# Audio tower kernel: channel-major first weights centred on TensorE, and a reordered start

## The chip, the cores and the metric

The kernel runs on all 8 cores of one Trainium2 chip. Each core works alone on its own stretch of the audio, with no traffic between cores. The metric is device time in microseconds (us) of the slowest core. A core has the engines TensorE (PE; its weight loads are listed as PEld), VectorE (DVE), ScalarE (ACT), GpSimd (POOL) and the issuing engine SyncE (SP). DMAs are issued by SP and by ACT.

## The reference, cut to what matters

The network is a stack of seven strided convolutions, then a projection, an attention layer and a small mixture of experts. Each convolution is followed by a LayerNorm over its 128 channels and a GELU:

```
CONVS = [(128, 10, 5)] + [(128, 3, 2)] * 4 + [(128, 2, 2)] * 2
...
h = x[:, None, :]
for w, g, b, s in zip(conv_ws, ln_gs, ln_bs, strides):
    h = _conv1d(h, w, s)
    h = jnp.swapaxes(h, -2, -1)
    h = _fp32_layernorm(h, g, b)
    h = jnp.swapaxes(h, -2, -1)
    h = jax.nn.gelu(h, approximate=False)
```

The first convolution has one input channel, 10 taps and a stride of 5. A LayerNorm subtracts the mean over output channels; the kernel gets the same by subtracting from the weights their mean over output channels, once ("centring"). With centred weights the variance of the first layer's output at a position is a quadratic form of the 10 samples in its window: window times the Gram matrix of the centred weights times window. So the kernel computes the first layer's scale from the windows and a Gram matrix, ahead of the convolution itself.

## The kernel before, in words

**Work and staging.** A core runs STEPS steps of 4096 positions of the first layer; step n of the deeper layers follows in a software pipeline, all written out in program order for each engine, with semaphores between engines. After the last step come the tail of the deep layers and the token part (projection, attention, experts). What follows concerns only what goes ahead of the steps, some 30 us.

**The start, as a chain.** (1) A first load, `front[:, small]` on SP (L472), brings a mask (80 columns) and the first weights as 10 rows of 128 channels. (2) DVE sums each row, scales the sum and adds it (L804 to L806): the centred weights `w0c`. (3) TensorE turns them to 128 channels by 10 taps (L536); that transpose needs the identity, which comes in `lasting`, second on ACT's queue (L1067). (4) DVE spreads the 10 columns to 80 (L808, `w0x`). (5) TensorE multiplies `w0x` with itself (L539) and DVE masks the result (L813): `gram`. (6) TensorE multiplies the first windows with it (`gram_z(-1)`, L552, eight records for four window blocks) and then those of the next step (`gram_z(0)`, L552 again). (7) DVE multiplies by the turned windows (`gram_q`, L821), sums (L828), takes a reciprocal root in nine small operations (L782 to L790) and scales the turned windows (L838, `XS`). (8) TensorE turns these back (`gram_turn`, L559) and DVE rounds them to a high and a low f16 half (`gram_scale`, L855 and L857, `XHL`). (9) TensorE runs the first layer's products on them (`layer0`, L643 to L646, and L650), ACT the GELUs (L1086), and the second layer's convolution follows (L606). Its statistics (L872), root and scaling on DVE (L888) end the start; the first L888 is used below as the mark of that end.

**Beside the chain.** A second copy of the first weights, `w0_rows`, has a DMA of its own (L484); DVE takes its means (L815, L816), POOL and ACT make f16 halves (POOL L1166, L1172, L1175, L1178, ACT L1071, L1073). The second layer's weights (`wconv`, taps 0 to 2, semaphore `w1_in`) are centred by DVE: `centre_mean` (L938 sum, L939 scaling) stands between `gram_q(-1)` and `gram_rsqrt(-1)` in DVE's order, with a wait for the load ahead of it; `centre` and the rounding (L943 to L948) come after `gram_scale(-1)`.

**Idle matmuls.** `start_busy(name)` (L530) runs some 128x512 f16 matmuls on zeros; START_FILL says how many at each of five places. They keep TensorE at work between the steps of the chain.

**Orders of issue.** SP issues front, `windows_turned` of step -1 (L452), `w0_rows` (L484), `windows` of step 0 (L449), the second layer's weights (L487), `windows_turned` of step 0, and the rest of the weights (L489, L490). ACT issues `windows` of step -1 (L449) and `lasting` (L1067), and then loads its GELU table.

Of the kernel before, what the change touches and what calls it, by code (L numbers as in the profile page):

```python
# [12 lines left out]
ALU = mybir.AluOpType  # L13
AX = mybir.AxisListType
# [4 lines left out]
CH = 128  # L19
# [6 lines left out]
TAPS = [10, 3, 3, 3, 3, 2, 2]  # L26
# [11 lines left out]

FRONT_SIZES = {"mask": XROWS, "w0": CH, "w0_rows": QUAD * CH, "take_high": 1}
FRONT_COLS = sum(FRONT_SIZES.values())  # L40
# [56 lines left out]
REST_HIGH_BEFORE = (2, ("L0", 0))  # L97
START_FILL = {"loads": 6, "expanded": 1, "masked": 2, "roots": 4, "scaled": 3}

# [128 lines left out]
def conv_tower(nc, d, keep):  # L228
# [3 lines left out]
    with ctx:  # L232
        def sb(name, shape, dt=f32):
            return ctx.enter_context(nc.sbuf_tensor(name, shape, dt))
# [4 lines left out]
        def sem(name):  # L239
            return ctx.enter_context(nc.semaphore(name))  # L240

        front = sb("front_constants", [128, FRONT_COLS])
        mask = front[0:XROWS, FRONT["mask"]]
        w0 = front[0:TAPS[0], FRONT["w0"]]
        w0_rows = front[0:SROWS, FRONT["w0_rows"]].rearrange("p (q c) -> p q c", q=QUAD)
        take_high = front[0:SROWS, FRONT["take_high"]]
        W = sb("conv_w", [128, 16, CH])
        Wsum = sb("conv_w_sum", [128, 16])
        w0sum = sb("w0_sum", [TAPS[0], 1])
        w0c = sb("w0_centred", [TAPS[0], CH])  # L250
        row_sum = sb("w0_rows_sum", [SROWS, QUAD])
# [56 lines left out]
        gains_ready = sem("gains_ready")  # L308
        w0_centred = sem("w0_centred")
        w0_turned = sem("w0_turned")  # L310
# [158 lines left out]
        def _(sp):  # L469
            small = slice(0, FRONT["w0"].stop)  # L470
            rows = slice(FRONT["w0_rows"].start, FRONT_COLS)
# [10 lines left out]

            load_turned_on(sp, -1)
            sp.dma_start(front[:, rows], d["front"][:, rows]).then_inc(rows_in, 16)  # L484
# [41 lines left out]
        def _(pe):  # L526
# [6 lines left out]
            start_busy("loads")  # L533
            pe.wait_ge(lasting_in, 16)
            pe.wait_ge(w0_centred, 1)
            nc.tensor.transpose(GB[:, 0:TAPS[0]], w0c[:], ident[0:TAPS[0], 0:TAPS[0]]).then_inc(w0_turned, 1)  # L536
            start_busy("expanded")
# [25 lines left out]
            gram_z(EARLY_GRAM)  # L563
            start_busy("roots")
            gram_turn(-1)
            start_busy("scaled")
# [226 lines left out]
        def _(dve):  # L793
            done = [0]

            def chained(ins):
# [4 lines left out]

            nc.vector.memset(idle[:], 0.0).then_inc(idle_ready, 1)  # L802
            dve.wait_ge(consts_in, 16)
            chained(nc.vector.reduce_sum(w0sum[:], w0, AX.X))  # L804
            chained(nc.vector.tensor_scalar(w0sum[:], w0sum[:], -1.0 / CH, None, ALU.mult))
            nc.vector.tensor_tensor(w0c[:], w0, w0sum[:].to_broadcast([TAPS[0], CH]), ALU.add).then_inc(w0_centred, 1)  # L806
            dve.wait_ge(w0_turned, 1)
            nc.vector.tensor_copy(  # L808
                w0x[:].rearrange("p (j k q) -> p j k q", j=HALF, q=QUAD),
                GB[:, 0:TAPS[0]].unsqueeze(1).unsqueeze(3).to_broadcast([128, HALF, TAPS[0], QUAD]),  # L810
            ).then_inc(w0_expanded, 1)
            dve.wait_ge(w0_turned, 2)
# [139 lines left out]
            rest = slice(REST, 16)  # L952
            gram_q(-1)
            dve.wait_ge(w1_in, 16)
            chained(centre_mean(first))
            gram_rsqrt(-1)
            gram_q(EARLY_GRAM)
            gram_scale(-1)
# [105 lines left out]
        def _(act):  # L1064

            load_windows_on(act, -1)
            act.dma_start(lasting[:], d["lasting"]).then_inc(lasting_in, 16)  # L1067
            act.wait_ge(probe_zero, 1)
# [994 lines left out]
def layout(inputs):  # L2063
# [22 lines left out]
    front[:XROWS, FRONT["mask"]] = chunk[:, None] == chunk[None, :]  # L2086
    front[:TAPS[0], FRONT["w0"]] = w0t

# [48 lines left out]
```

## Time and profile before

| what | us |
|---|---|
| median of the 3 runs shown | 257.63 (257.0 to 259.05) |
| the profiled execution's own time | 258.09 |
| its span, slowest core (cores 1 and 6) | 256.3 |
| spans of the 8 cores | 254.0 to 256.3 |
| PE busy in that span | 233.0 (91%) |
| DVE busy | 204.2 (80%) |
| ACT busy | 164.2 (64%) |
| POOL busy | 141.4 (55%) |

The span is measured from the first to the last instruction of a core; the execution's own time holds 1.8 us more. Matmul ends are modelled, so busy PE does not mean PE at its peak. The records of TensorE's clock tell a level only from their first change on: ahead of it a row shows 1.00 whatever the engine does, and the spacing of equal matmuls has to be read instead.

### The profile page before, as it was taken

How to read it: one execution, taken by the hardware profiler on the slowest of the kernel's cores; microseconds unless marked ns; L12 is line 12 of the kernel's file. 1: busy time of each engine (PE TensorE's matmuls, PEld its weight loads, DVE VectorE, ACT ScalarE, POOL GpSimd, SP SyncE). 2: the span in 40 equal slices, each digit the busy share in tenths (PEclk: the TensorE clock that was granted, in tenths of full speed). 3: DMA queues.
4: the chain of work that ended last, by engine and by line, in shares of the span. 5: the costliest groups of instructions: out<-in, count | busy, mean ns of one | idle time of the engine just before them, and what ended most of it. 6: DMA issues, size and time to landing. Idle time of an engine off the chain costs nothing. (4 is left out here: it accounts for less than half of the span.)

```text
span 256.3 us, 7045 instructions; the slowest of 8 cores (254.0 to 256.3 us)
## 1 busy us (share of the span) xinstructions
PE 233.0 (91%) x2645; PEld 182.1 (71%) x2645; DVE 204.2 (80%) x701; ACT 164.2 (64%) x309; POOL 141.4 (55%) x166
## 2 busy tenths in 40 slices
PE   5989998998899999999998998799898997889994
PEld 1636967987799899889977997464444674746673
DVE  1688689989897888889875998977568968867975
ACT  2117697499478949877895763558165697645440
POOL 3605679569848958786986754393970050003341
PEclk9999999999999999999999999999999999579999
DMA  6601150033024003001700000000000000000001
GB/s 143 192 19 60 38 164 1 28 95 97 18 67 136 0 22 118 0 9 35 207 9 4 4 3 0 0 4 0 0 3 0 0 4 3 3 0 3 0 3 47
DMA packets 8395, 9.84 MB, mean 38 GB/s; under 512 B 1981, under 2 KB 7048, under 8 KB 8360
## 3 DMA queue, kind: packets, MB, share of 16 engines
q1 hardware_dynamic: 8120, 9.15, 13.0%
q8 instruction: 21, 0.34, 0.6%
q10 hardware_dynamic: 240, 0.24, 0.3%
q14 instruction: 14, 0.11, 0.2%
HBM read 7.73 MB, written 0.29 MB: 31 GB/s over the span
## 5 line engine op out<-in xcount | busy, mean ns | idle before, releaser
L444 POOL TENSOR_TENSOR act<-gelu,act 128x512 f16<-128x512 f32 (+2 forms) x91 | 94.8, 1050 | 45.5 <-ACT act L408 34.6
L606 PE MATMUL Y<-conv_w_high,act 128*128 128x128 f16 x1104 | 105.2, 221 | 4.1 <-POOL act L444 3.4
L606 PE MATMUL Y<-conv_w_low,act 128*128 128x128 f16 x552 | 97.1, 220 | 0.0
L606 PEld LDWEIGHTS Y<-conv_w_high,act 128*128 128x128 f16 x1104 | 88.4, 99 | 7.8 <-POOL act L444 5.9
L1086 ACT ACTIVATE gelu<-E,ident_and_gains,gain_scaled 128x512 f32<-128x512 f32 (+2 forms) x91 | 68.4, 758 | 40.0 <-PE E L650 21.5
L606 PEld LDWEIGHTS Y<-conv_w_low,act 128*128 128x128 f16 x552 | 54.6, 99 | 3.6 <-issue 0.3
L408 ACT ACTIVATE act<-gelu 128x512 f16<-128x512 f32 (+2 forms) x81 | 48.8, 610 | 0.8 <-POOL act L436 0.6
L872 DVE BATCH_NORM_STATS2 stats<-Y 128x6 f32<-128x256 f32 x96 | 36.5, 421 | 8.2 <-PE Y L606 7.7
L628 PE MATMUL E<-ident_and_gains,scaled 128*128 128x128 f32 x186 | 28.8, 276 | 3.2 <-DVE scaled L888 2.9
L888 DVE TENSOR_TENSOR scaled<-Y,rsqrt_g 128x512 f32<-128x512 f32 (+3 forms) x49 | 30.6, 659 | 0.8
L2005 POOL TENSOR_TENSOR hidden_low<-hidden,hidden_high 128x384 f16<-128x384 f32 x9 | 8.4, 930 | 34.5 <-ACT hidden_high L1724 34.5
L628 PEld LDWEIGHTS E<-ident_and_gains,scaled 128*128 128x128 f32 x186 | 20.4, 141 | 7.0 <-DVE scaled L888 4.8
L650 PE MATMUL E<-windows_stacked,w_stacked 120*128 120x512 f16 x44 | 17.3, 394 | 2.1 <-ACT gelu L1086 1.9
L656 PE MATMUL Y<-conv_w_high 128*128 128x512 f16 (+1 forms) x64 | 14.7, 369 | 0.0
L1086 ACT ACTIVATE E<-E,ident_and_gains,gain_scaled 128x512 f32<-128x512 f32 (+2 forms) x9 | 5.1, 595 | 11.8 <-PE E L628 11.8
L1724 ACT ACTIVATE hidden_high<-hidden 128x384 f16<-128x384 f32 x9 | 4.7, 522 | 9.6 <-DVE hidden L1920 9.6
L1384 PE MATMUL bank<-conv_w_high 128*128 128x512 f16 x40 | 10.4, 402 | 0.0
L656 PEld LDWEIGHTS Y<-conv_w_high 128*128 128x128 f16 x64 | 6.1, 99 | 5.7 <-issue 0.5
L406 DVE CAST act<-gelu 128x512 f16<-128x512 f32 x10 | 5.2, 521 | 4.7 <-POOL act L436 4.6
L530 PE MATMUL Y<-idle_work 128*128 128x512 f16 x16 | 7.8, 630 | 1.2 <-DVE idle_work L802 1.2
L1995 POOL TENSOR_TENSOR values_and_one<-values_as_they_come,attn_scale 128x576 f32<-128x576 f32 x1 | 1.1, 1147 | 13.4 <-DVE values_normed_halves L1843 13.4
L1929 DVE SCALAR_TENSOR_TENSOR resid<-bank,cw,resid 128x192 f32<-128x192 f32 x24 | 8.3, 411 | 0.1
(421 smaller groups left out, 437.0 us busy)
## 6 DMA issues: line engine op xcount, KB each, us to landing
windows_stacked<-windows_high_low SPq DMA_DIRECT2D x33, 40.0 KB
raw<-in_w SPq DMA_DIRECT2D x6, 192.0 KB, 2.9
raw<-in_w SPq DMA_DIRECT2D x12, 96.0 KB, 2.6
windows_turned<-in_windows_turned SPq DMA_DIRECT2D x6, 160.0 KB, 2.6
raw<-in_w SPq DMA_DIRECT2D x3, 288.0 KB, 4.2
windows<-in_windows SPq DMA_DIRECT2D x5, 160.0 KB, 2.6
conv_w<-in_wconv SPq DMA_DIRECT2D x1, 640.0 KB, 7.9
conv_w<-in_wconv SPq DMA_DIRECT2D x2, 192.0 KB, 6.4
```

The lines of the kernel that those rows point to most:

```text
L408: ins = nc.scalar.activation(dst, src, ACT.Copy)
L444: ins = ops.tensor_tensor(act_cols(layer, 1, col, cols, s), gelu_place(u, n)[:, c:c + cols], act_cols(layer, 0, col, cols, s), ALU.subtract)
L606: last = nc.tensor.matmul(Y[YPAIR[g]][:, n, :], src[:, part, c:c + 255:2], wt_part[:, w + tap, :], start=(k == 0), stop=(k == 3 * taps - 1))
L628: last = nc.tensor.transpose(E[bank_of(u, n)][:, t * 128:t * 128 + 128], T[YPAIR[g]][:, place, :], ident[:])
L650: nc.tensor.matmul(E[bank_of(u, n)][:], W0P[:, c % 4, :], S[:, c // 4, :], start=True, stop=True)\
L656: nc.tensor.matmul(dst, WH[:, 0, :], WH[:, 0:tiles, :].rearrange("p t c -> p (t c)"), start=True, stop=True)
L872: made = nc.vector.bn_stats(stats[:, p, :], pair)
L888: nc.vector.tensor_tensor(T[YPAIR[g]][:, p, :], Y[YPAIR[g]][:, p, :], group_root[g][5][:, p].unsqueeze(2).to_broadcast([128, len(places), ...
L1086: ins = nc.scalar.activation(gelu_place(u, n)[:, c:c + cols], E[bank_of(u, n)][:, c:c + cols], ACT.Gelu, scale=gain_s[:, layer:layer + 1], ...
L1384: nc.tensor.matmul(B[7][:], WH[:, 0, :], WH[:, 0:COLS // CH, :].rearrange("p t c -> p (t c)"), start=True, stop=True)
L1929: ins = v.scalar_tensor_tensor(h0[:, g, :], pair(out_banks(n), g), cw[:, g, e:e + 1], h0[:, g, :], ALU.mult, ALU.add)
L2005: nc.gpsimd.tensor_tensor(UL[:, n, :], U[n % 2][:], UH[:, n, :], ALU.subtract).then_inc(S["hid_low"], 1)
```

## The change

The first load now brings, beside the mask, the first weights already laid out as 128 channels by 80 columns (`w0x`) and a 128x128 centring matrix (identity minus 1/128); it has 288 columns instead of 208. TensorE multiplies the two, DVE copies the 80 columns out of PSUM. DVE's three operations on 10 rows, the transpose and the spreading copy are gone, and with them the first wait for `lasting`; `gram_turn(-1)` now waits for `lasting`. `windows_turned` of step -1 moves from second on SP's queue to second on ACT's, ahead of `lasting`. `centre_mean` of the second layer's weights, with its wait, moves from ahead of `gram_rsqrt(-1)` to behind `gram_q(0)`. The idle matmuls go from 6, 1, 2, 4, 3 to 4, 1, 1, 6, 2.

```
-FRONT_SIZES = {"mask": XROWS, "w0": CH, "w0_rows": QUAD * CH, "take_high": 1}
+FRONT_SIZES = {"mask": XROWS, "w0x": XROWS, "centre": CH, "w0_rows": QUAD * CH, "take_high": 1}
...
-START_FILL = {"loads": 6, "expanded": 1, "masked": 2, "roots": 4, "scaled": 3}
+START_FILL = {"loads": 4, "expanded": 1, "masked": 1, "roots": 6, "scaled": 2}
...
         def _(sp):
-            small = slice(0, FRONT["w0"].stop)
+            small = slice(0, FRONT["centre"].stop)
...
-            load_turned_on(sp, -1)
             sp.dma_start(front[:, rows], d["front"][:, rows]).then_inc(rows_in, 16)
...
             start_busy("loads")
-            pe.wait_ge(lasting_in, 16)
-            pe.wait_ge(w0_centred, 1)
-            nc.tensor.transpose(GB[:, 0:TAPS[0]], w0c[:], ident[0:TAPS[0], 0:TAPS[0]]).then_inc(w0_turned, 1)
+            pe.wait_ge(consts_in, 16)
+            nc.tensor.matmul(GB[:, 0:XROWS], centre_channels, w0x_raw, start=True, stop=True).then_inc(w0_turned, 1)
             start_busy("expanded")
...
             start_busy("roots")
+            pe.wait_ge(lasting_in, 16)
             gram_turn(-1)
             start_busy("scaled")
...
             nc.vector.memset(idle[:], 0.0).then_inc(idle_ready, 1)
+            dve.wait_ge(w0_turned, 1)
+            nc.vector.tensor_copy(w0x[:], GB[:, 0:XROWS]).then_inc(w0_expanded, 1)
             dve.wait_ge(consts_in, 16)
-            chained(nc.vector.reduce_sum(w0sum[:], w0, AX.X))
-            chained(nc.vector.tensor_scalar(w0sum[:], w0sum[:], -1.0 / CH, None, ALU.mult))
-            nc.vector.tensor_tensor(w0c[:], w0, w0sum[:].to_broadcast([TAPS[0], CH]), ALU.add).then_inc(w0_centred, 1)
-            dve.wait_ge(w0_turned, 1)
-            nc.vector.tensor_copy(
-                w0x[:].rearrange("p (j k q) -> p j k q", j=HALF, q=QUAD),
-                GB[:, 0:TAPS[0]].unsqueeze(1).unsqueeze(3).to_broadcast([128, HALF, TAPS[0], QUAD]),
-            ).then_inc(w0_expanded, 1)
...
             gram_q(-1)
+            gram_rsqrt(-1)
+            gram_q(EARLY_GRAM)
             dve.wait_ge(w1_in, 16)
             chained(centre_mean(first))
-            gram_rsqrt(-1)
-            gram_q(EARLY_GRAM)
             gram_scale(-1)
             chained(centre(first))
...
             load_windows_on(act, -1)
+            load_turned_on(act, -1)
             act.dma_start(lasting[:], d["lasting"]).then_inc(lasting_in, 16)
...
-    front[:TAPS[0], FRONT["w0"]] = w0t
+    front[:, FRONT["w0x"]] = w0t.T[:, rows % 40 // 4]
+    front[:, FRONT["centre"]] = np.eye(CH) - 1.0 / CH
```

## Rows read from the trace of the kernel before

**Rows 1.** Timeline of DVE, core 1: start us, us, instruction, [idle before, releaser]

```profile
4.21 0.27 DVE L804 TENSOR_REDUCE w_sum<-front_constants 10x1 f32<-10x128 f32 x1 [3.07 <-DMA front_constants<-in_front]
5.87 0.24 DVE L808 COPY w_expanded<-gram_bank 128x80 f32<-128x80 f32 x1 [0.91 <-PE gram_bank L536]
6.76 0.24 DVE L813 TENSOR_TENSOR gram<-gram_bank,front_constants 80x80 f32<-80x80 f32 x1 [0.64 <-PE gram_bank L539]
...
9.24 0.50 DVE L821 TENSOR_TENSOR gram_bank<-gram_bank,windows_turned 128x320 f32<-128x320 f32 x1 [1.45 <-PE gram_bank L552]
9.65 0.55 DVE L938 TENSOR_REDUCE conv_w_sum<-conv_w 128x3 f32<-128x384 f32 x1
10.23 0.76 DVE L939 TENSOR_SCALAR conv_w_sum<-conv_w_sum 128x3 f32<-128x3 f32 x1
11.02 0.50 DVE L828 TENSOR_REDUCE gram_bank<-gram_bank 128x32 f32<-128x320 f32 x1
13.37 0.49 DVE L838 TENSOR_TENSOR windows_scaled<-windows_turned,gram_bank 128x320 f32<-128x320 f32 x1
15.03 0.69 DVE L855 CAST windows_high_low<-gram_bank 80x512 f16<-80x512 f32 x1 [0.76 <-PE gram_bank L559]
31.26 1.29 DVE L888 TENSOR_TENSOR scaled<-Y,rsqrt_g 128x512 f32<-128x512 f32 x2
```

**Rows 2.** Spans of three cores, first to last instruction

```profile
core 0: 255.4 us, clock 0.960
core 1: 256.3 us, clock 0.980
core 7: 254.0 us, clock 0.959
```

**Rows 3.** Timeline of DVE, core 7: the same marks

```profile
9.69 0.17 DVE L939 TENSOR_SCALAR conv_w_sum<-conv_w_sum 128x3 f32<-128x3 f32 x1
28.76 1.29 DVE L888 TENSOR_TENSOR scaled<-Y,rsqrt_g 128x512 f32<-128x512 f32 x2
```

**Rows 4.** Timeline of DVE, core 0: the same marks

```profile
7.87 0.69 DVE L815 TENSOR_REDUCE w_rows_sum<-front_constants 120x4 f32<-120x512 f32 x1 [1.47 <-DMA front_constants<-in_front]
10.65 0.55 DVE L938 TENSOR_REDUCE conv_w_sum<-conv_w 128x3 f32<-128x384 f32 x1 [1.47 <-DMA conv_w<-in_wconv]
15.99 0.69 DVE L855 CAST windows_high_low<-gram_bank 80x512 f16<-80x512 f32 x1 [0.76 <-PE gram_bank L559]
29.97 1.29 DVE L888 TENSOR_TENSOR scaled<-Y,rsqrt_g 128x512 f32<-128x512 f32 x2
```

**Rows 5.** Timeline of PE, core 1

```profile
7.37 1.83 PE L552 MATMUL gram_bank<-gram,windows 80*128 80x80 f32 x8
8.99 1.91 PE L552 MATMUL Y<-gram,windows 80*128 80x80 f32 x8
10.70 1.91 PE L530 MATMUL Y<-idle_work 128*128 128x512 f16 x4
13.91 1.08 PE L559 MATMUL gram_bank<-ident_and_gains,windows_scaled 128*80 128x128 f32 x4 [1.30 <-DVE windows_scaled L838]
14.78 1.49 PE L530 MATMUL Y<-idle_work 128*128 128x512 f16 x3
16.06 0.63 PE L643 MATMUL E<-windows_high_low,w_first_high 80*128 80x512 f16 x1
16.49 0.63 PE L644 MATMUL E<-windows_high_low,w_first_low 80*128 80x512 f16 x1
```

**Rows 6.** Stretches of core 0: busy us of PE, PEld, DVE, ACT, POOL, then granted clock, DMA

```profile
16.00:18.00 2.00, 2.00 (x6) 0.66 (x5) 1.93 (x4) 0.00 (x0) 0.00 (x0) 0.54 0.00 0
18.00:20.00 2.00, 1.69 (x9) 0.60 (x7) 1.83 (x7) 1.64 (x3) 0.00 (x0) 1.00 0.18 61
```

**Rows 7.** A stretch of core 1, same columns; the last is GB/s

```profile
2.00:4.00 2.00, 1.94 (x5) 0.44 (x3) 0.00 (x0) 1.15 (x2) 0.61 (x2) 1.00 0.88 221
```

**Rows 8.** Timeline of PE, core 0

```profile
8.34 2.00 PE L552 MATMUL Y<-gram,windows 80*128 80x80 f32 x8 [0.76 <-DMA windows<-in_windows]
```

**Rows 9.** Timeline of POOL, core 1, and (last row) core 0

```profile
9.81 1.15 POOL L1172 TENSOR_TENSOR w_first_low<-front_constants,w_rows_high 40x512 f16<-40x512 f32 x1 [0.81 <-ACT w_rows_high L1071]
12.15 1.15 POOL L1178 TENSOR_TENSOR w_stacked<-front_constants,w_rows_high 120x512 f16<-120x512 f32 x1
...
13.12 1.15 POOL L1178 TENSOR_TENSOR w_stacked<-front_constants,w_rows_high 120x512 f16<-120x512 f32 x1
```

**Rows 10.** Timeline of DVE, core 5, and (last row) core 6

```profile
10.26 0.55 DVE L938 TENSOR_REDUCE conv_w_sum<-conv_w 128x3 f32<-128x384 f32 x1 [2.37 <-DMA conv_w<-in_wconv]
...
10.57 0.55 DVE L938 TENSOR_REDUCE conv_w_sum<-conv_w 128x3 f32<-128x384 f32 x1 [1.48 <-DMA conv_w<-in_wconv]
```

**Rows 11.** Timeline of DVE, core 4

```profile
31.25 1.29 DVE L888 TENSOR_TENSOR scaled<-Y,rsqrt_g 128x512 f32<-128x512 f32 x2
```

More of the change, by code:

```diff
@@ L243, in conv_tower @@
         mask = front[0:XROWS, FRONT["mask"]]
-        w0 = front[0:TAPS[0], FRONT["w0"]]
+        w0x_raw, centre_channels = front[:, FRONT["w0x"]], front[:, FRONT["centre"]]
         w0_rows = front[0:SROWS, FRONT["w0_rows"]].rearrange("p (q c) -> p q c", q=QUAD)
@@ L248, in conv_tower @@
         Wsum = sb("conv_w_sum", [128, 16])
-        w0sum = sb("w0_sum", [TAPS[0], 1])
-        w0c = sb("w0_centred", [TAPS[0], CH])
         row_sum = sb("w0_rows_sum", [SROWS, QUAD])
@@ L308, in conv_tower @@
         gains_ready = sem("gains_ready")
-        w0_centred = sem("w0_centred")
         w0_turned = sem("w0_turned")
```

## The prediction

> **What bounds the kernel now.** I read the cores' spans first, then DVE's timeline of the start on each core, then PE's, then the stretches with the granted clock. The spans differ by 2.3 us though all cores run the same program. DVE's timeline says where: the first L888, the end of the start, comes at 31.26 us on core 1, 29.97 on core 0 and 28.76 on core 7 [rows 1, 3, 4], and from there to the end of the span [rows 2] it is 225.0, 225.4 and 225.2 us. So what the start loses or gains arrives at the end nearly whole, and the prediction is the time of the first L888 on the slowest core.
>
> Within the start there are two halves. Up to the first L855 (XHL) it is one chain that hops between DMA, DVE and PE: every row of core 1 has an idle stretch in brackets that names the last hop [rows 1]. From XHL to L888 it is 13.98 us on core 0 (15.99 to 29.97) and 16.23 on core 1 (15.03 to 31.26). The difference is TensorE's clock. On core 0 the record rises to 2.4 GHz within 16 to 18 us [rows 6]; on core 1 two 512-column matmuls are 0.43 us apart at 16 us [rows 5], which is 1.2 GHz, and its clock record's first change comes only when the convolutions have run. On core 0 DVE has no idle gap in that half: 13.98 us is DVE's own work, and a faster PE buys no more than that.
>
> **The change part by part, on core 1.**
>
> *First load.* It grows from 208 to 288 columns, 104 to 144 KB. Core 1 moves 221 GB/s at 2 to 4 us [rows 7], so 40 KB take 0.18 us alone and 0.36 with as much of ACT's queue beside them. I take +0.3 (ends: 0 if the other queue is what ends last, +0.7 if the load stretches with its bytes over the 2 us after issue). The Trainium skill, "DMA: Bandwidth & Descriptors", "Issuing engines are not separate DMA queues", says that DMAs from different issuers run on the same 16 engines and interleave, so that windows_turned on ACT's queue buys no bandwidth; by it the estimate is the 0.36, and the sum 0.06 us worse. No row here separates the two.
>
> *Centring.* Before, L804 to the start of the copy L808 is 1.66 us, in which PE also waits for lasting. Now a matmul of 128x128 by 128x80 stands there. The nearest row is the Gram product, 0.65 us from the copy's end (6.11) to L813 (6.76); I take 0.70 for 128 stationary columns instead of 80 (ends 0.65 and 0.9). Copy to mask stays 0.89. The mask comes at 4.21 + 0.3 + 0.70 + 0.89 = 6.10 instead of 6.76: **−0.66**.
>
> *Idle matmuls ahead of gram_z.* Two after the Gram product become one. gram_z starts 0.61 after L813 [rows 1, 5]; the mask, its semaphore and a weight load need some 0.45: **−0.16** (ends 0 and −0.3). gram_z starts at 6.55, not 7.37. gram_q follows 1.87 later as before, at 8.42. The turned windows must have landed by then: before, gram_q never waited for them. On ACT's queue they have 320 KB to their end, which with as much from SP at 221 GB/s is about 3 us after the first issue plus the latency of the first load; I cost them at nothing, hidden by gram_z.
>
> *centre_mean.* L938 and L939 leave the chain: L821 to L838 was 13.37 − 9.24 = 4.13, and is 0.53 to the sum (the product's own 0.50 and the 0.03 that lie between L939's end and L828) plus the 2.35 from L828 to L838, 2.88: **−1.25**. L838 at 11.30. On cores where L938 waits for its load the wait goes too (1.47 us on core 0 [rows 4], 2.37 on core 5 and 1.48 on core 6 [rows 10]). In its new place the load has until about 12.1, and its latest sum began at 10.65: costed at nothing.
>
> *Six idle matmuls ahead of gram_turn, not four.* The turn could start 0.54 after L838, at 11.84. PE goes on: second gram_z 1.62 after the first, idle ones 1.71 later, six at 0.43 each: 6.55 + 1.62 + 1.71 + 2.56 = 12.44. **+0.60 given back** at 1.2 GHz, nothing if the clock has risen by then. L855 follows the turn by 1.12 as before: XHL at 13.56 instead of 15.03, **−1.47** in sum. DVE's own end is close behind: gram_q(0), sum and scaling fill the 0.76 us that DVE was idle ahead of L855, and L939 is held by POOL (10.23 + 0.76 = 10.99, just as L1172 ends at 10.96 [rows 9]; 0.17 on core 7 without that [rows 3]). POOL's L1178 ends at 13.30; L939 would fall into it and L855 follow at 13.4. The first layer's products also need L1178, and start 0.7 after XHL: no wait.
>
> *Three idle matmuls after the turn become two.* L643 began 0.3 us after its operand was there [rows 1, 5]; this goes, hidden behind DVE if the clock is up.
>
> *The clock.* Before, core 1's PE stood idle 1.30 us ahead of the turn, ran turn and three idle matmuls for 2.15 us and went on to products with 80 rows. Core 0 did the same and rose at that point; core 1 did not. Now six idle matmuls, the turn and two more run without a pause for 4.3 us. I take it that all cores are at 2.4 GHz before or with the first products, so the second half is 13.98 on all: **−2.25** on core 1. About 0.4 of it is lost again, since a late core has 225.0 left where core 0 has 225.4. Core 1: 13.56 + 13.98 + 225.4 = 252.9.
>
> *The slowest core.* It will be one whose loads come late, as core 0: windows of step 0 hold the second gram_z until 8.34 [rows 8]. Then 8.34 + 1.71 + 2.56 + 1.12 = 13.73 for XHL, 27.7 for L888, and 253.1 for the span, 3.2 under 256.3. The profiled execution took 258.09, so 254.9; the median of the runs shown is 0.46 lower, so **254.4 us**.
>
> **Rivals.**
>
> *One core's clock stays low up to the convolutions.* For it: before, core 1 and core 4 (L888 at 31.25 [rows 11]) did so. Against it: the longer unbroken run ahead of L643. Such a core has 13.73 + 16.23 + 225.0 = 255.0, 1.3 us under before: 256.3 us. Chance 0.17.
>
> *POOL holds L939 on the core with late rows.* Core 0's L1178 runs 13.12 to 14.27 [rows 9] and hangs on the rows' landing (L815 at 7.87 [rows 4]), which nothing here makes earlier. L939 would come some 5.1 us after L815, at 13.0 to 13.1, right at the change from one POOL operation to the next. If it loses, XHL is at 14.35 and the span 14.35 + 13.98 + 225.4 = 253.7: 255.0 us. The Trainium skill, "SBUF — State Buffer", "SBUF: two separate sides", calls this an exclusive lock on a shared port pair, where the later instruction fully blocks; the end of L939 with L1172 agrees, 10.99 and 10.96. Chance 0.17.
>
> *The start is set by the loads.* If the bytes before the second layer's weights and the next turned windows (both now needed by 12 us) come as late as what was saved, gram_scale only changes its releaser. For it: three cores waited over 1.4 us for these weights before [rows 4, 10]. Against: they had landed by 10.65 on the latest. 257.6 us, chance 0.12. That the change does not do what it says would give the same.
>
> *Slower.* DVE runs in order, so in its new place the wait for the second layer's weights holds gram_scale, and with it everything after. L888 comes at 31.26 again when XHL is at 31.26 − 13.98 = 17.28; sum and scaling take 0.8, so the break-even is a landing at 16.5, nearly 6 us after the latest seen, and each us beyond costs one: 260.3 with a landing at 19.2. Chance 0.08, with whatever in the later steps dislikes another phase.
>
> **How the numbers follow.** The forecast has 0.46; its own range is 253.2 to 255.2 (first load +0 to +0.7, six idle matmuls costing 0 to 0.6). The whole range reaches up over the rival with the low clock, plus half a microsecond for a late load, and leaves out the two last: 253.0 to 256.8. About 1% (2.6 us, so 255.05) is what a measurement of this kernel tells from no change. The forecast lies 0.65 us beyond it; most of its weight, half of POOL's rival and a little of the clock's make 0.60 for faster; 0.33 within; 0.07 slower.
>
> **What would show it.** The mask at about 6.1, gram_z at 6.5, L838 at 11.3, L855 near 13.6 on most cores; L939 behind gram_q(0), ended by a POOL operation; the turn released by PE's own idle matmuls, not by L838; matmuls of 512 columns 0.22 us apart from the first products on, on all cores; first L888 at 27 to 28; 225 us from there. Wrong are: the clock step, if L643 still runs at 0.43 us spacing on some core; the chain, if L938 or gram_q shows a DMA as releaser; the carry-over, if L888 moves and the span does not follow.

## The result, and the profile after

The changed kernel takes **255.16 us** (median of 6 runs, 254.91 to 256.0); the kernel before, run on the same chip beside it, 257.94 (257.0 to 259.05). The ratio is **0.9895 [0.987, 0.992]**: 2.8 us, about 1%. That is 0.76 us above the forecast of 254.4. Medians and ratios here and below leave out executions in the chip's slower state, of which w0x_only (279.15 us) and mean_again (276.08 us) had one each.

| mean over the 8 cores of the profiled execution, us | before | after |
|---|---|---|
| mask multiplied in (L813, now L803) | 6.24 | 6.07 |
| windows scaled, XS (L838, now L828) | 13.48 | 11.27 |
| first `gram_turn` (L559, now L554) | 14.02 | 12.48 |
| XHL (L855, now L845) | 15.13 | 13.63 |
| from XHL to the mark | 15.10 | 13.96 |
| the mark, first scaling (L888, now L878) | 30.23 | 27.59 |
| from the mark to the core's end | 225.14 | 225.32 |
| span | 255.37 | 252.90 |
| span of the slowest core | 256.3 | 254.1 |
| the execution's own time | 258.09 | 255.86 |

Both halves of the start gain, 1.50 us up to XHL and 1.14 behind it; 0.18 is given back after the mark. The work itself hardly changed: over the whole span PE is busy 229.7 us (90%), DVE 203.7 (80%), ACT 163.9, POOL 141.4.

The first view is the cores' spans with their mean granted clock; it answers [rows 2].

```profile
core 0: 252.9 us, clock 0.986
core 1: 252.6 us, clock 0.986
...
core 3: 254.1 us, clock 0.973
core 4: 253.3 us, clock 0.977
```

Core 1, the slowest before, is now among the fastest. Cores 3 and 4 have a lower mean clock than the rest; that comes back below.

DVE's timeline of core 1 (start, duration, engine, line, operation, output<-input, shapes; in brackets the idle time ahead of it and what ended it) answers [rows 1]:

```profile
5.94 0.24 DVE L803 TENSOR_TENSOR gram<-gram_bank,front_constants 80x80 f32<-80x80 f32 x1 [0.72 <-PE gram_bank L534]
...
8.27 0.50 DVE L811 TENSOR_TENSOR gram_bank<-gram_bank,windows_turned 128x320 f32<-128x320 f32 x1 [0.52 <-PE gram_bank L547]
...
11.15 0.49 DVE L828 TENSOR_TENSOR windows_scaled<-windows_turned,gram_bank 128x320 f32<-128x320 f32 x1
11.55 0.49 DVE L811 TENSOR_TENSOR Y<-Y,windows_turned 128x320 f32<-128x320 f32 x1
11.95 0.54 DVE L928 TENSOR_REDUCE conv_w_sum<-conv_w 128x3 f32<-128x384 f32 x1
12.53 0.76 DVE L929 TENSOR_SCALAR conv_w_sum<-conv_w_sum 128x3 f32<-128x3 f32 x1
13.46 0.69 DVE L845 CAST windows_high_low<-gram_bank 80x512 f16<-80x512 f32 x1 [0.17 <-PE gram_bank L554]
...
27.04 1.29 DVE L878 TENSOR_TENSOR scaled<-Y,rsqrt_g 128x512 f32<-128x512 f32 x2
```

From L811 to L828 there are 2.88 us, where there were 4.13 from L821 to L838 [rows 1]: sum and scaling of the second layer's weights now stand behind L828, beside PE's turn, and no bracket names a DMA. The mark comes at 27.04 instead of 31.26.

PE's timeline of the same core answers [rows 5]:

```profile
4.23 0.71 PE L531 MATMUL gram_bank<-front_constants 128*128 128x80 f32 x2 [1.15 <-DMA front_constants<-in_front]
...
6.23 2.00 PE L547 MATMUL gram_bank<-gram,windows 80*128 80x80 f32 x8
8.02 1.91 PE L547 MATMUL Y<-gram,windows 80*128 80x80 f32 x8
9.73 2.77 PE L526 MATMUL Y<-idle_work 128*128 128x512 f16 x6
12.29 1.06 PE L554 MATMUL gram_bank<-ident_and_gains,windows_scaled 128*80 128x128 f32 x4
13.14 0.81 PE L526 MATMUL Y<-idle_work 128*128 128x512 f16 x2
14.29 0.38 PE L639 MATMUL E<-windows_high_low,w_first_high 80*128 80x512 f16 x1 [0.34 <-DVE windows_high_low L845]
14.50 0.38 PE L640 MATMUL E<-windows_high_low,w_first_low 80*128 80x512 f16 x1
```

The turn has no bracket: its operand was ready at 11.64 and the six idle matmuls ran until 12.29. Before, four of them ended 1.30 us ahead of the turn. The first products are 0.21 us apart (0.43 before), so TensorE is at 2.4 GHz where it was at 1.2. The clock's record rises at 12.56 to 14.26 us on all eight cores; before, at 17.83 to 25.57 (cores 0, 5 and 7 had a first rise at 4.17 to 4.55 that had ended by 7.97).

On two cores it did not last. The view by stretches (busy time and count of each engine, then the granted clock, DMA share, GB/s), core 3:

```profile
16.00:18.00 2.00, 1.69 (x8) 0.50 (x6) 1.83 (x7) 2.00 (x4) 0.25 (x1) 1.00 0.17 58
18.00:20.00 2.00, 1.01 (x5) 0.67 (x5) 1.83 (x8) 1.61 (x3) 1.76 (x2) 0.85 0.55 164
20.00:22.00 2.00, 2.00 (x20) 1.92 (x19) 1.97 (x4) 1.41 (x2) 0.39 (x2) 0.50 0.00 0
22.00:24.00 2.00, 2.00 (x26) 1.60 (x25) 1.93 (x5) 1.12 (x2) 0.88 (x1) 0.80 0.11 29
```

and core 0, which stayed at full clock:

```profile
18.00:20.00 2.00, 1.01 (x8) 0.63 (x8) 1.86 (x7) 1.68 (x3) 1.76 (x2) 1.00 0.61 164
20.00:22.00 2.00, 2.00 (x36) 1.88 (x35) 1.93 (x5) 1.63 (x3) 0.38 (x2) 1.00 0.03 8
```

PE is busy half of 18 to 20 us on both. On core 3 the clock falls there (19.39 us) and is back at 22.80; 20 matmuls run from 20 to 22 us where core 0 runs 36. DVE then waits for them, which it does not do on core 0:

```profile
23.91 0.76 DVE L862 BATCH_NORM_STATS2 stats<-Y 128x6 f32<-128x256 f32 x2
26.43 0.76 DVE L862 BATCH_NORM_STATS2 stats<-Y 128x6 f32<-128x256 f32 x2 [1.76 <-PE Y L602]
```

(DVE's timeline of core 3.) From XHL to the mark it is 13.58 or 13.59 us on six cores and 15.08 and 15.10 on cores 3 and 4. Core 3 sets the time: 13.72 + 15.08 + 225.3 = 254.1.

### The profile page after: what moved, and what is told of

It reads as the page before. It is cut to its first block and busy times, and to the rows that moved or that the text cites. A ratio compares the mean times of both kernels' runs of the same rounds, so it can differ in the third digit from the quotient of the medians.

```text
span 254.1 us, 7041 instructions; the slowest of 8 cores (252.1 to 254.1 us)
## 1 busy us (share of the span) xinstructions
PE 229.7 (90%) x2644; PEld 180.6 (71%) x2644; DVE 203.7 (80%) x698; ACT 163.9 (64%) x309; POOL 141.4 (56%) x166
## 5 line engine op out<-in xcount | busy, mean ns | idle before, releaser
L878 DVE TENSOR_TENSOR scaled<-Y,rsqrt_g 128x512 f32<-128x512 f32 (+3 forms) x49 | 30.6, 658 | 0.8
L1844 DVE TENSOR_TENSOR weights_turned_low<-bank,weights_turned_high 128x336 f16<-128x336 f32 x12 | 5.9, 505 | 2.6 <-ACT bank L1680 2.5
```

What stands on the lines that cost most here:

```text
L878: nc.vector.tensor_tensor(T[YPAIR[g]][:, p, :], Y[YPAIR[g]][:, p, :], group_root[g][5][:, p].unsqueeze(2).to_broadcast([128, len(places), ...
L1844: v.tensor_tensor(unit_weights(1, n), unit_scores(n), unit_weights(0, n), ALU.subtract).then_inc(S["p_low"], 1)
```

## The experiments

**Theory A**: the move of `centre_mean(first)` is the gain. It shortens DVE's chain, and because PE then no longer stands idle ahead of the turn, the clock rises there. **Theory B**, the prediction's: the centring's shorter chain, the six idle matmuls and the move each carry their term, and the longer unbroken run of idle matmuls raises the clock. The table gives, for each kernel, what the profiled execution shows in the mean over its cores (XHL; from XHL to the mark), on how many cores the second stretch is over 14.5 us, and the ratio to the kernel before on the same chip.

| kernel | `centre_mean` | median us | ratio [95%] | XHL | to the mark | cores over 14.5 |
|---|---|---|---|---|---|---|
| before | early | 257.94 | 1 | 15.13 | 15.10 | 6 |
| w0x_only | early | 258.7 | 1.001 [0.9991, 1.0029] | 15.22 | 15.04 | 5 |
| fill_only | early | 258.42 | 1.0007 [0.9992, 1.0022] | 14.69 | 14.66 | 4 |
| old_mean | early | 258.53 | 1.0022 [0.9998, 1.0046] | 15.21 | 14.99 | 6 |
| gap_filled | early | 257.26 | 0.9969 [0.9951, 0.9987] | 15.64 | 13.84 | 1 |
| after | late | 255.16 | 0.9895 [0.987, 0.992] | 13.63 | 13.96 | 2 |
| mean_only | late | 254.8 | 0.9877 [0.9835, 0.9919] | 13.49 | 13.66 | 0 |
| mean_again | late | 255.17 | 0.9876 [0.9855, 0.9897] | 13.31 | 14.13 | 2 |
| old_fill | late | 254.82 | 0.9873 [0.9841, 0.9905] | 13.19 | 13.66 | 0 |
| turned_on_sp | late | 255.57 | 0.9893 [0.9871, 0.9915] | 13.99 | 13.79 | 1 |
| old_fill_keep | late | 254.9 | 0.9887 [0.985, 0.9925] | 13.10 | 13.72 | 0 |
| old_fill_keep_noscale | late | 254.87 | 0.9908 [0.9872, 0.9943] | 13.23 | 13.72 | 0 |
| second_on_act | late | 255.17 | 0.988 [0.9855, 0.9905] | 13.67 | 13.46 | 0 |

### One part alone

**mean_only**: the kernel before with this edit and no other.

```diff
             gram_q(-1)
-            dve.wait_ge(w1_in, 16)
-            chained(centre_mean(first))
             gram_rsqrt(-1)
             gram_q(EARLY_GRAM)
+            dve.wait_ge(w1_in, 16)
+            chained(centre_mean(first))
             gram_scale(-1)
```

> The kernel before with one part of the change alone: the sum and scaling of the second layer's weights move behind gram_q(0). Theory (the end of the start carries over one to one, and two halves make it: the chain up to XHL, and the clock behind it): L838 comes 1.25 us earlier on cores that did not wait for those weights and 2.5 us or more on those that did, XHL likewise; the half behind XHL stays spread over 14 to 16.3 us, since the idle matmuls are as before; the time falls by 1.2 to 1.6 us. Rival A (only the clock paid, the chain was hidden): XHL moves and the time stays within 0.3 us. Rival B (the loads set the start): L838 gets a DMA as its releaser in place of L938, and neither XHL nor the time moves.

254.8 us, ratio 0.9877: the whole gain of the change, from one part, and some twice the expected 1.2 to 1.6 us. The expectation had the stretch behind XHL stay spread; it fell to 13.66 us in the mean. PE's timeline of core 1:

```profile
10.59 1.91 PE L530 MATMUL Y<-idle_work 128*128 128x512 f16 x4
12.55 1.07 PE L559 MATMUL gram_bank<-ident_and_gains,windows_scaled 128*80 128x128 f32 x4
13.42 1.49 PE L530 MATMUL Y<-idle_work 128*128 128x512 f16 x3
14.70 0.63 PE L643 MATMUL E<-windows_high_low,w_first_high 80*128 80x512 f16 x1
15.13 0.43 PE L644 MATMUL E<-windows_high_low,w_first_low 80*128 80x512 f16 x1
15.39 0.38 PE L646 MATMUL E<-windows_high_low,w_first_high 80*128 80x512 f16 x1
```

With four idle matmuls, as before, the turn follows them without a bracket, since XS now comes at 12.01. The clock rises within the first products (0.63 us for the first, 0.38 for the third). No core is over 14.5.

**fill_only**: the kernel before with the new idle counts alone.

```diff
-START_FILL = {"loads": 6, "expanded": 1, "masked": 2, "roots": 4, "scaled": 3}
+START_FILL = {"loads": 4, "expanded": 1, "masked": 1, "roots": 6, "scaled": 2}
```

> The kernel before with the new numbers of idle matmuls alone (4, 1, 1, 6, 2 for 6, 1, 2, 4, 3). Theory: XHL stays where it was within 0.3 us (PE is done with six before L838 is), the clock rises around the turn on all cores, and the half behind XHL is 13.6 us, or 15.1 where the clock falls back once; the slowest core then gains 0.9 to 1.7 us. Rival A (only the clock paid): the whole 2.8 us. Rival C (the clock rises by luck of each core's phase, whatever the idle matmuls): the half behind XHL stays spread over 14 to 16.3 us and the time within 0.3.

258.42 us, no change, and against theory B. Six idle matmuls are enough on four cores (1, 4, 5, 6: turn at 12.65 to 13.04, 13.6 us from XHL to the mark) and not on the four whose XS comes later (turn at 13.85 to 15.11, 15.3 to 16.1 us). PE's timeline of core 0, one of the latter:

```profile
10.38 2.58 PE L530 MATMUL Y<-idle_work 128*128 128x512 f16 x6
15.11 0.64 PE L559 MATMUL gram_bank<-ident_and_gains,windows_scaled 128*80 128x128 f32 x4 [2.14 <-DVE windows_scaled L838]
15.58 0.59 PE L530 MATMUL Y<-idle_work 128*128 128x512 f16 x2
16.62 0.59 PE L643 MATMUL E<-windows_high_low,w_first_high 80*128 80x512 f16 x1 [0.44 <-DVE windows_high_low L855]
17.00 0.63 PE L644 MATMUL E<-windows_high_low,w_first_low 80*128 80x512 f16 x1
```

The idle matmuls end at 12.96, DVE still waits for its weights and sums them, and PE stands 2.14 us. The clock had risen at 12.65 on this core, is down again at 16.07, and stays down until 26.31.

**w0x_only**: the kernel before with the channel-major first weights and the centring product alone (the columns `w0x` and `centre` in the first load, the matmul and the copy, the wait for `lasting` moved to the turn); idle counts, `centre_mean` and the queue of the turned windows as before.

```diff
-            pe.wait_ge(lasting_in, 16)
-            pe.wait_ge(w0_centred, 1)
-            nc.tensor.transpose(GB[:, 0:TAPS[0]], w0c[:], ident[0:TAPS[0], 0:TAPS[0]]).then_inc(w0_turned, 1)
+            pe.wait_ge(consts_in, 16)
+            nc.tensor.matmul(GB[:, 0:XROWS], centre_channels, w0x_raw, start=True, stop=True).then_inc(w0_turned, 1)
...
+            dve.wait_ge(w0_turned, 1)
+            nc.vector.tensor_copy(w0x[:], GB[:, 0:XROWS]).then_inc(w0_expanded, 1)
```

> The kernel before with channel-major first weights centred on TensorE alone: windows_turned stays on SP, the second weights' sum and the idle matmuls stay as before. Theory: the mask comes 0.2 to 0.7 us earlier, gram_z with it, XHL by as much on cores where the second weights have landed and by nothing on those that wait for them; the slowest core gains 0.2 to 0.5 us, hardly to be told from nothing. Rival B (the loads set the start): the 40 KB more in the first load eat it, mask and time stay.

258.7 us, no change, as rival B had it. The product does shorten the way from the first load's landing to the mask: 1.62 us in the mean of this kernel's cores, 2.14 before. But the load with 288 columns lands later (4.55 against 4.10 in the mean), and the mask comes at 6.17 instead of 6.24.

### One part undone

**old_fill**: the changed kernel with the idle counts of before.

```diff
-START_FILL = {"loads": 4, "expanded": 1, "masked": 1, "roots": 6, "scaled": 2}
+START_FILL = {"loads": 6, "expanded": 1, "masked": 2, "roots": 4, "scaled": 3}
```

> The changed kernel with the old numbers of idle matmuls (6, 1, 2, 4, 3). Theory: XHL is 0.2 to 0.6 us earlier than in the changed kernel (four idle matmuls no longer hold the turn), but the clock rises late on some cores, whose half behind XHL is 15 to 16.3 us; the time is 0.5 to 1.5 us above the changed kernel's, 255.7 to 256.7. Rival C (the idle matmuls do not decide the clock): the same time as the changed kernel, or 0.3 less.

254.82 us, ratio 0.9873. XS at 11.40 in the mean, as in the changed kernel (11.27), the turn 0.63 later instead of 1.21, XHL at 13.19 instead of 13.63; no core over 14.5. The theory that the clock would then rise late on some cores falls: its latest rise is at 15.37 us. The new counts are not needed for the clock and hold the turn by 0.4 to 0.6 us.

**old_mean**: the changed kernel with the move of `centre_mean` undone.

```diff
             gram_q(-1)
+            dve.wait_ge(w1_in, 16)
+            chained(centre_mean(first))
             gram_rsqrt(-1)
             gram_q(EARLY_GRAM)
-            dve.wait_ge(w1_in, 16)
-            chained(centre_mean(first))
```

> The changed kernel with one part undone: the second weights' sum and scaling, with their wait, stand ahead of the root again. The theory after the first four runs: the move of that sum made the whole gain, in both halves; in the first by its own time and the wait, in the second because TensorE no longer stands idle ahead of gram_turn, so that the clock rises there. Then this kernel is back at 257.5 to 259 us, with L838 at 12.2 to 14.6, and cores whose turn comes over 0.8 us after the idle matmuls take 15 to 16.3 us behind XHL. Rival (the other parts hold a share): 256 to 257 us.

258.53 us: everything else of the change together gives nothing. PE's timeline of core 3:

```profile
9.74 2.77 PE L526 MATMUL Y<-idle_work 128*128 128x512 f16 x6
14.64 1.05 PE L554 MATMUL gram_bank<-ident_and_gains,windows_scaled 128*80 128x128 f32 x4 [2.13 <-DVE windows_scaled L828]
15.48 1.06 PE L526 MATMUL Y<-idle_work 128*128 128x512 f16 x2
16.56 0.58 PE L639 MATMUL E<-windows_high_low,w_first_high 80*128 80x512 f16 x1
16.94 0.63 PE L640 MATMUL E<-windows_high_low,w_first_low 80*128 80x512 f16 x1
```

The pause ahead of the turn is back (2.13 us), and so are the products at 1.2 GHz.

**turned_on_sp**: the changed kernel with the load of the turned windows back on SP's queue.

```diff
+            load_turned_on(sp, -1)
             sp.dma_start(front[:, rows], d["front"][:, rows]).then_inc(rows_in, 16)
...
             load_windows_on(act, -1)
-            load_turned_on(act, -1)
```

> The changed kernel with the load of windows_turned(-1) back on SyncE's queue, ahead of the rows' load: the one part not yet undone. Theory: where it is issued decides nothing, since VectorE's first use of it, gram_q at 8.8 us, comes 3 to 4 us behind its landing (4.4 to 5.4 us) on either queue; 255.2 us, within 0.4 of the changed kernel. Rival: back on SyncE it lands earlier but holds the rows' load, whose chain through ScalarE and GpSimd ends the stacked weights at 13.1 to 14.3 us and holds VectorE's scaling of the second weights; then the time is 0.3 to 0.6 us longer.

255.57 us, 0.4 above the changed kernel, but the ratio to the kernel before beside it is 0.9893 against 0.9895: the queue decides nothing that this measurement can tell. The rows' load, which the rival saw held, lands at 6.6 to 7.6 us (6.1 to 7.6 in the changed kernel). The expectation had the turned windows land at the same time on either queue; on ACT's they land at 6.4 to 7.8 us, on SP's at 5.6 or earlier. `gram_q` reads them at 8.0 or later in both kernels, which is 0.85 to 2.03 us behind the landing in the changed kernel and not 3 to 4.

### The clock by itself

**gap_filled**: the kernel before with ten idle matmuls ahead of the turn instead of four, and nothing else; DVE's chain keeps its length.

```diff
-START_FILL = {"loads": 6, "expanded": 1, "masked": 2, "roots": 4, "scaled": 3}
+START_FILL = {"loads": 6, "expanded": 1, "masked": 2, "roots": 10, "scaled": 3}
```

> The kernel before with ten idle matmuls instead of four between the second gram_z and gram_turn, nothing else. It tells the clock from the sum: the sum stays in DVE's chain and L838 stays late, but TensorE has no idle time ahead of the turn. Theory (the clock rises when that idle time is gone): no core stays at 1.2 GHz, all take 13.6 to 14 us behind XHL; XHL comes at 14.6 to 16.0, held by PE's own idle matmuls on early cores; the time falls by 1 to 2.5 us, to 256 to 257.3. Rival (the clock needs the turn to come early, not without a gap): some cores stay over 15 us behind XHL, and the time stays at 258 or rises to 259 with the later turns.

257.26 us, ratio 0.9969: a little faster though XHL comes 0.5 us later (15.64), because the stretch behind it falls from 15.10 to 13.84 us. PE's timeline of core 3:

```profile
11.42 4.47 PE L530 MATMUL Y<-idle_work 128*128 128x512 f16 x10
15.68 0.82 PE L559 MATMUL gram_bank<-ident_and_gains,windows_scaled 128*80 128x128 f32 x4
16.34 0.81 PE L530 MATMUL Y<-idle_work 128*128 128x512 f16 x3
17.38 0.38 PE L643 MATMUL E<-windows_high_low,w_first_high 80*128 80x512 f16 x1 [0.22 <-DVE windows_high_low L855]
```

There is no pause ahead of the turn and the products start at 2.4 GHz. Six cores take 13.58 to 13.60 us, core 2, the only one on which a pause is left (0.96 us), 14.16, and core 5, whose clock rose at 13.95 and fell at 20.78, 14.98. So the clock is a mechanism of its own, worth 1.26 us in the mean behind XHL, and what mostly decides it is whether PE stands still ahead of the turn.

### Towards a faster version

**old_fill_keep**: old_fill with five idle matmuls in pauses of the first layer, meant against the fall of the clock at 19.4 us.

```diff
-START_FILL = {"loads": 6, "expanded": 1, "masked": 2, "roots": 4, "scaled": 3}
+START_FILL = {"loads": 6, "expanded": 1, "masked": 2, "roots": 4, "scaled": 3, "bank": 1, "stacked": 1, "turn": 3}
...
+            start_busy("bank")
             layer0(2, 0)
             layer0(3, 0)
+            start_busy("stacked")
             layer0(QUAD, 0)
+            start_busy("turn")
             gram_turn(EARLY_GRAM)
```

> The changed kernel with the old numbers of idle matmuls and five new ones in PE's pauses among the first layer's products (one ahead of the third, one ahead of the fifth, three ahead of the second gram_turn). In the changed kernel two of eight cores fell back to 1.2 GHz at 19.4 to 19.6 us, after a stretch with pauses, and took 15.1 us instead of 13.6 behind XHL. Theory (the pauses let it fall): no core falls back in any run, all cores take 13.6 to 13.9; the median is 254.4 to 254.8, and the runs of 256 us that the first kernels showed are gone. Rival (the fall does not hang on them, or the new matmuls hold the products): still one run in four at 256, or all cores 0.3 us later.

254.9 us, ratio 0.9887, not told apart from old_fill. One of its four runs (255.78) still has a core at 254.0 us with a mean clock of 0.972.

**old_fill_keep_noscale**: the same, with L929's scaling folded into the subtraction behind it, so that POOL has nothing to hold there.

```diff
-                chained(centre_mean(first))
+                chained(nc.vector.reduce_sum(Wsum[:, first], W[:, first, :], AX.X))
...
-                return nc.vector.tensor_tensor(W[:, taps, :], W[:, taps, :],
-                                               Wsum[:, taps].unsqueeze(2).to_broadcast([128, taps.stop - taps.start, CH]), ALU.add)
+                return nc.vector.scalar_tensor_tensor(W[:, taps, :], Wsum[:, taps].unsqueeze(2).to_broadcast([128, taps.stop - taps.start, CH]),
+                                                      -1.0 / CH, W[:, taps, :], ALU.mult, ALU.add)
```

> As the kernel before this one, and DVE's scaling of the second weights' sum (L929 in the changed kernel) is gone: its factor goes into the operation that adds the mean. That scaling took 0.17 us alone and up to 1.12 while POOL ran L1169-type work beside it, ahead of the rounding of XHL. Theory (POOL's hold on it sets XHL on some cores): the rounding is ended by gram_turn on all cores, XHL comes 0 to 0.6 us earlier, 0.2 in the mean, and the slowest core gains 0.1 to 0.4 us: 254.1 to 254.6. Rival (the turn comes no earlier, so nothing is won; or the sum itself is now what is held): the same time as without it.

254.87 us, ratio 0.9908. The hold is gone (XHL is 1.11 to 1.16 us behind the turn on all cores), the time is not lower: three of the seven runs are at 256.2 to 256.8, each with one core at 254.4 to 255.0 us and a mean clock of 0.96 on it.

**second_on_act**: mean_only, and the third layer's negative means from ScalarE's idle stretch in place of DVE's sum and scaling.

```diff
-            dve.wait_ge(w2_in, 16)
-            chained(nc.vector.reduce_sum(Wsum[:, second], W[:, second, :], AX.X))
-            nc.vector.tensor_scalar(Wsum[:, second], Wsum[:, second], -1.0 / CH, None, ALU.mult).then_inc(second_link, 1)
...
+            act.wait_ge(w2_in, 16)
+            for k in range(TAPS[1], REST):
+                ins = nc.scalar.activation(WH[:, k, :], W[:, k, :], ACT.Copy, scale=-1.0 / CH, accum_out=Wsum[:, k:k + 1])
+            ins.then_inc(second_link, 1)
```

> The kernel before with two edits: centre_mean(first) goes behind gram_q(EARLY_GRAM), as in the change, and the third layer's weights (taps 4 to 6) get their negative means from three activations of ScalarE with an accumulated sum, in its idle stretch from 10.1 to 15.1 us, in place of the reduce and the scaling on VectorE (0.54 + 0.43 us inside the half from XHL to the first group's scaling). Theory A, VectorE's chain is the bound up to the end of that half and what it saves is carried to the end: the half falls from 13.6 to 12.6 us, and the time from 254.8 to 253.9. Theory B, TensorE's stream of convolutions, which runs without a pause from 18.8 us on and which VectorE meets again at 29.3 us (0.56 us of waiting there), is the bound right behind: the half falls by up to 0.97 us, the way from the mark to the end grows by as much, and the time is that of mean_again within 0.3 us. I hold B for likelier (0.6 to 0.4).

255.17 us, ratio 0.988: the same as mean_again beside it (255.17, 0.9876). From XHL to the mark it is 13.46 us on all eight cores, 0.12 less than with the operations on DVE, not 0.97. DVE's timeline of core 0:

```profile
23.11 0.75 DVE L872 BATCH_NORM_STATS2 stats<-Y 128x6 f32<-128x256 f32 x2
24.69 0.76 DVE L872 BATCH_NORM_STATS2 stats<-Y 128x6 f32<-128x256 f32 x2 [0.83 <-PE Y L606]
```

DVE reaches the statistics earlier and waits 0.83 us for PE. So with the clock up, DVE's own work and PE's convolutions are within 0.12 us of each other in this stretch, and DVE cannot be shortened with profit there. The first expectation falls; the second held, though PE is met already inside the stretch and not only at 29.3 us.

**mean_again**: mean_only once more, in the same comparison (its diff is that of mean_only).

> The move of centre_mean(first) alone, a second time, beside the other runs of this call: 254.8 us again (254.6 to 255.0), ratio to the kernel before 0.987 to 0.990. If the changed kernel's other parts had a gain of their own it would have to come out above 255.2.

255.17 us, ratio 0.9876. The median is above the expected 254.6 to 255.0, the ratio as the first time (0.9877): between comparisons the ratio holds, a few tenths of a microsecond do not. Two of its eight profiled cores are over 14.5 us. On core 6 the clock falls at 19.68, as on core 3 of the changed kernel. Core 3 is another case: by the stretches,

```profile
8.00:10.00 2.00, 2.00 (x8) 0.96 (x7) 1.79 (x9) 1.25 (x3) 1.19 (x2) 0.50 0.96 190
...
18.00:20.00 2.00, 2.00 (x9) 1.20 (x8) 1.59 (x3) 1.60 (x3) 1.67 (x2) 0.50 0.14 49
20.00:22.00 2.00, 2.00 (x23) 1.88 (x22) 1.86 (x3) 1.42 (x2) 0.38 (x2) 0.63 0.04 8
```

its clock had been up from 4.41 to 7.83 and stayed at 1.2 GHz until 21.48, although PE stood only 0.41 us ahead of the turn.

**What follows.** The four kernels that leave `centre_mean` early and do not fill the pause have 21 of 32 cores over 14.5 us; the eight with it late have 5 of 64, and their ratios, 0.987 to 0.991, overlap. Sorted by PE's pause ahead of the first `gram_turn`, over all 13 profiles: of the 31 cores that show one (0.39 us or more) 22 are over 14.5 us, of the 73 that show none 5, and on each of these 5 the clock had risen and fell again. The pause's length does not order them: 2.83 us on core 0 of the kernel before went with 13.98 us, 0.69 us on core 6 of old_mean with 15.66. So theory A stands for the gain; the pause goes with most of the low clocks, not with all of them. No version was shown faster than the changed kernel; mean_only and old_fill have the smallest medians (254.8) with intervals that hold its ratio.

## Why the prediction was right or wrong

The time came out inside the forecast's range, but not by the forecast's path in every step.

*The start arrives at the end.* Right: 225.14 us from the mark to the end before, 225.32 after, in the mean (224.5 to 225.5 core by core, in both).

*First load.* Taken at +0.3. Over the six kernels with 208 columns it lands at 4.06 to 4.29 us in the mean of the cores, over the seven with 288 at 4.31 to 4.74; the means of the two groups, 4.12 and 4.50, are 0.38 apart. The sharing of engines between queues that the Trainium skill states in "DMA: Bandwidth & Descriptors", "Issuing engines are not separate DMA queues", agrees: the estimate by it was 0.36, and 0.18 without it.

*Centring, −0.66.* **This term was mis-sized.** It was read off core 1, the latest core of the eight at the mask (6.76 where the mean is 6.24), because `lasting` landed last there (5.52; mean 5.04). Over the same two groups of kernels landing to mask falls from 2.23 to 1.68 us, so the net of load and centring is −0.17. Core 1 itself gained 0.82 and met the forecast of 6.10 with 5.94, in part by luck: its first load landed at 4.18 us in both kernels, so the +0.3 did not fall due. The price of an outlier is not that of the part, and the part's 0.17 brings no time that w0x_only could show.

*One idle matmul fewer, −0.16.* On core 1 the product starts 0.29 us behind the mask instead of 0.61, 0.02 beyond its lower end. No run shows that it moves the time.

*`centre_mean`, −1.25.* Right in place; too small for the other cores. On core 1 the 2.88 us from L811 to XS are as forecast. In the mean XS came 2.21 us earlier, and 2.01 with this part alone (mean_only), since the wait for the load (0.88 to 2.37 us on cores 0, 5, 6 and 7) and POOL's hold of L939 (which took 0.43 to 1.08 us, and 0.17 on core 7) leave the chain with it.

*Six idle matmuls, +0.60.* Right: the turn follows XS by 1.21 us in the mean, by 0.63 in old_fill. It costs 0.44 us at XHL and, beside the move, brings nothing for the clock; the two ratios do not tell it from nothing.

*POOL's hold of the scaling.* Right as a mechanism and no larger than allowed for. DVE's timeline of core 6, the one with the latest rows:

```profile
12.88 1.12 DVE L929 TENSOR_SCALAR conv_w_sum<-conv_w_sum 128x3 f32<-128x3 f32 x1
14.03 0.69 DVE L845 CAST windows_high_low<-gram_bank 80x512 f16<-80x512 f32 x1
```

and POOL's of the same core:

```profile
12.82 1.15 POOL L1169 TENSOR_TENSOR w_stacked<-front_constants,w_rows_high 120x512 f16<-120x512 f32 x1
```

L929 ends at 14.00, POOL's operation at 13.97, and XHL follows at 14.03: the rival's case without its full price (14.35). The exclusive lock that the Trainium skill states in "SBUF — State Buffer", "SBUF: two separate sides", agrees: the DVE instruction ends 0.03 us behind POOL's. On cores 3 and 4 XHL follows L929 in the same way, with 1.03 and 1.00 us for L929.

*The clock, −2.25 on core 1.* The direction was right, **the cause only in part**. That a run of PE without a pause goes with the rise was right; that the six idle matmuls make that run was not. fill_only has them and four of its cores stay low; old_fill does not have them and all its cores rise. What closes PE's pause is that XS comes 2 us earlier, the same edit that was costed as −1.25 on DVE alone. That the term came out all the same is luck: that edit was part of the change. Its size was also off, −2.65 on core 1 (16.23 to 13.58): the 13.98 us called DVE's own work [rows 4] held 0.84 us for L967, a scaling of three columns, beside an operation of POOL that ends 0.04 us ahead of it; it takes 0.43 in the changed kernel's core 0, and that difference is the whole step to 13.58.

*The slowest core.* **Wrong mechanism.** The forecast took a core with late rows, 13.73 + 13.98 + 225.4 = 253.1. The slowest is core 3. Its windows of step 0 landed at 8.41, and the turn started at 12.69, close to the forecast's 12.61; XHL at 13.72 met the 13.73 by luck: the turn ran at 2.4 GHz, in 0.60 us where core 1's took 1.06, and it was L929 that held XHL. PE's and DVE's timelines of core 3:

```profile
12.69 0.60 PE L554 MATMUL gram_bank<-ident_and_gains,windows_scaled 128*80 128x128 f32 x4
```

```profile
12.66 1.03 DVE L929 TENSOR_SCALAR conv_w_sum<-conv_w_sum 128x3 f32<-128x3 f32 x1
13.72 0.69 DVE L845 CAST windows_high_low<-gram_bank 80x512 f16<-80x512 f32 x1
```

Then it took 15.08 us because the clock fell back at 19.39. That fall is no step or rival of the prediction (its low clock was one that never rose), and it accounts for the 1.0 us between 253.1 and 254.1, and so for the profiled 255.86 against 254.9.

*From the profiled execution to the median, −0.46.* **This term was mis-sized too**: without it the forecast is 254.9, 0.26 under the median instead of 0.76. In the three executions in which no core's mean clock is under 0.98 the slowest core takes 253.1, 253.3 and 253.4 us, close to the forecast's 253.1, and the execution 254.91 to 255.23. The 0.46 came from one profiled execution against three others; against the six of the kernel before (257.94) the same 258.09 is only 0.15 above the median.

*The rivals.* The wait for the second layer's weights is no releaser in its new place: they land by 10.9 us on the latest core and are first read at 11.7 or later. Neither the loads, nor a clock that never rose, nor the slower case came about.

## What to carry to other kernels

Before giving each part of a change its own price, ask which part moves the one event that the others hang on: here a single reordering on DVE shortened the chain and also closed the pause that kept TensorE at 1.2 GHz, and the idle matmuls added for that purpose were worth nothing beside it. Price a part on the mean of the cores and not on the slowest one, whose delays may be its own. And when a stretch looks like one engine's own work, look for the next engine's slack in it: here it was 0.12 us, so that 0.97 us taken off DVE bought nothing.

## What the runs showed of the hardware that was not expected

- TensorE's clock can fall back in a stretch where PE is half busy (1.01 of 2.00 us at 18 to 20 us), on some cores and not on others with the same busy time. It costs 1.5 us from XHL to the mark. Why cores 3 and 4 fell and core 2, whose clock rose at the same time (12.80 and 12.81 on cores 2 and 4), did not, is open. All five such falls in the profiles (the others are on core 6 of mean_again, core 6 of turned_on_sp and core 5 of gap_filled) come within 0.3 us of the start of the second `gram_turn`, ahead of which PE stands 0.78 to 0.86 us; on core 2 that turn had started at 18.86 us, not at 19.36 or later. Five idle matmuls in these pauses did not end the occasional 256 us runs.
- A core whose clock was up early (4.41 to 7.83 us) and fell can stay low to 21.48 us with PE nearly without a pause behind it (0.41 us ahead of the turn, 0.33 us ahead of the first product; mean_again, core 3). A pause ahead of the turn is thus not the only way to a low clock.
- One DVE scaling of 128x3 numbers took from 0.17 to 1.12 us, depending on POOL's operation beside it; folding it away freed XHL of it and left the time where it was.
- An activation with an accumulated sum on ScalarE is two instructions in the trace, 0.29 us and 0.19 us for reading the sum; three of them took 0.99 us (11.12 to 12.11) in a stretch that had been idle.
